# Shared expert's down products moved behind the unit loop, and one of a token tile's one-hot rows moved from GpSimd to ScalarE

**Profile.** How to read it: one execution, slowest core, us unless ns; L and a number is a source line. 1 busy time by engine, 2 the same in 40 slices (tenths; PEclk the granted TensorE clock), 3 DMA queues, 4 the chain that set the end, 5 groups by cost and what they waited for, 6 DMA issues and landing times. The chain is left out here.

```text
span 1232.6 us, 17414 instructions
## 1 busy us (share of the span) xinstructions
PE 971.5 (79%) x5364; PEld 629.4 (51%) x5364; DVE 782.5 (63%) x2247; ACT 519.0 (42%) x1131; POOL 525.2 (43%) x548
## 2 busy tenths in 40 slices
PE   7899889899999998000002989999988889999887
PEld 6666745677777776000001543333332367688565
DVE  6468897255454433366545588888887569877465
ACT  3221366344444443000001546777767462534553
POOL 3110068776666662777774542111111243453000
PEclk9989975899999999555555999999999999999899
DMA  4060160666666665533331741233311300110001
GB/s 156 1 271 18 51 140 16 174 200 192 191 194 192 190 191 162 164 101 97 99 96 52 234 135 49 70 83 74 74 19 25 118 26 27 51 53 1 1 18 51
DMA packets 74521, 125.00 MB, mean 101 GB/s; under 512 B 12282, under 2 KB 52288, under 8 KB 73024
## 3 DMA queue, kind: packets, MB, share of 16 engines
q1 hardware_dynamic: 58944, 81.80, 21.7%
q0 software_dynamic: 15360, 41.96, 12.3%
q10 hardware_dynamic: 128, 0.13, 0.0%
HBM read 83.80 MB, written 35.66 MB: 97 GB/s over the span
## 5 line engine op out<-in xcount | busy, mean ns | idle before, releaser
L1546 POOL DMA_INDIRECT h_t<-modulated_rows,ga_rows x192 | 181.7, 946 | 81.5 <-PE ps L1120 41.1
L2033 DVE CUSTOM_DVE_ANT_0 masked<-ps,causal 128x128 f32<-128x128 f32 (+7 forms) x256 | 181.1, 755 | 40.7 <-PE ps L1832 39.8
L145 PE MATMUL ps<-consts,xn 128*128 128x128 f32 x128 | 19.6, 303 | 185.0 <-PEq L78 104.2
L1558 POOL DMA_INDIRECT big<-expert_rows,slot x128 | 126.0, 985 | 60.4 <-issue 40.5
L2013 ACT ACTIVATE xn<-ps 128x512 f32<-128x512 f32 (+3 forms) x256 | 111.7, 511 | 44.5 <-PE ps L1854 43.6
L1465 DVE SCALAR_TENSOR_TENSOR xn<-big,weights,xn 128x256 f32<-128x256 f32 x128 | 62.4, 488 | 84.1 <-DMA big<-expert_rows,slot 80.1
L145 PEld LDWEIGHTS ps<-consts,xn 128*128 128x128 f32 x128 | 16.5, 158 | 190.0 <-issue 109.9
L1275 ACT COPY h_t<-ps 128x512 f32<-128x512 f32 x96 | 56.3, 586 | 126.4 <-PE ps L1120 126.3
L1162 PE MATMUL ps<-room,rows_b 64*128 x384 | 108.0, 402 | 0.0
L1451 DVE COPY h_t<-ps 128x512 f32<-128x512 f32 x96 | 66.4, 692 | 65.3 <-PE ps L1162 64.5
L1140 PE MATMUL ps<-big,h_t 128*128 x768 | 102.3, 276 | 0.0
(11 more groups left out here) (322 smaller groups left out, 2221.1 us busy)
## 6 DMA issues: line engine op xcount, KB each, us to landing
expert_rows<-h_t SPq DMA_DIRECT2D x96, 256.0 KB, 2.3
qk<-qk_parts SPq DMA_DIRECT2D x72, 128.0 KB, 2.7
big<-in_gu SPq DMA_DIRECT2D x8, 1024.0 KB, 11.4
qk_parts<-parts SPq DMA_DIRECT2D x16, 384.0 KB, 2.6
raw<-in_mlp SPq DMA_DIRECT2D x16, 384.0 KB, 3.1
room<-in_down SPq DMA_DIRECT2D x4, 1024.0 KB, 10.8
h_t<-modulated_rows,ga_rows POOLq DMA_INDIRECT x192
h_t<-qk_parts SPq DMA_DIRECT2D x24, 128.0 KB, 2.8
```

The source lines that it names most:

```text
L1546: nc.gpsimd.indirect_dma_start(xg[:, u % 4, i, :], None, row_dram, bass.IndirectOffsetOnAxis(ap=idxg[:, 2 * u + i:2 * u + i + 1].bitcast(U ...
L1558: nc.gpsimd.indirect_dma_start(yg[:, t % 2, k, :], None, y_dram, bass.IndirectOffsetOnAxis(ap=slots[:, n:n + 1].bitcast(U32), axis=0))\
L2033: nc.vector.tensor_tensor_reduce(masked[:, at % 2, 0:k], ps[:, bank:bank + (k + GW - 1) // GW, :] .rearrange("p a n -> p (a n)")[:, 0:k], ...
```

**Timings so far.**

| Stretch (us from the span's start) | PE busy | DVE busy | ACT busy | POOL busy | granted PE clock |
|---|---|---|---|---|---|
| 172.5 to 188, list | 14.93 | 14.82 | 11.88 | 15.50 | 0.50 |
| 188 to 213, list | 25.00 | 18.33 | 18.15 | 21.16 | 0.50 |
| 213 to 222 | 1.27 | 0.58 | 0.47 | 6.26 | 0.50 |
| 222 to 476, unit loop | 254.00 | 114.88 | 108.54 | 175.46 | 0.99 |
| 476 to 520 | 11.74 | 16.37 | 4.57 | 21.30 | 0.67 |
| 520 to 650, combination | 1.97 | 72.41 | 1.45 | 98.33 | 0.50 |

**Reference program.**

```python
h = _layernorm(x, axis=-1) * (1 + cb) + sb
logits = h @ gate_w.T
topv, topi = jax.lax.top_k(logits, TOP_K)          # TOP_K = 8 of E = 64
rw = jax.nn.softmax(topv, axis=-1)
W = jnp.zeros((N, E)).at[jnp.arange(N)[:, None], topi].set(rw)
gate, up = split(jnp.einsum('nh,eih->nei', h, gu_w))   # I = 64 each
out = jnp.einsum('nei,ehi->nh', silu(gate) * up * W[:, :, None], dp_w)
sh_inter = jax.nn.silu(h @ sh_gate_w.T) * (h @ sh_up_w.T)
sh_out = sh_inter @ sh_down_w.T                    # SI = 64, H = 256
out = out + jax.nn.sigmoid(h @ sh_gate1_w.T) * sh_out
x = x + gb * out
```

**Change tried.** GpSimd now makes three of the eight one-hot rows and ScalarE five. The down products leave the list loop: TensorE makes them behind the last unit, when the banks that they use are free, and ScalarE reads them out behind its last unit. In the place of the wait for all shared outputs, the unit loop starts behind a wait for the shared expert's first activations.

```diff
-            KP = 4
+            KP = 3
...
                     def shared_down(t):
 
                         pe.wait_ge(s_shp, t // 4 + 1)
-                        if t < 4:
-                            pe.wait_ge(s_shs, t + 1)
-                        else:
+                        if t >= 4:
                             pe.wait_ge(s_she, t - 3)
                         nc.tensor.matmul(ps[:, S_BANK0[t % 4], 0:D], sh_in[:, t * P:(t + 1) * P], shdown,
                                          start=True, stop=True).then_inc(s_shd_p, 1)
...
-                    pe.wait_ge(s_shd, 16)
                     for t in range(NT):
...
                         last.then_inc(s_l, 1)
-                        shared_down(t)
...
                     pe.wait_ge(s_regs, 1)
-                    pe.wait_ge(s_she, NT)
+                    pe.wait_ge(s_shs, NG)
...
                             down(u - 3)
+                    pe.wait_ge(s_shd, 16)
+                    pe.wait_ge(s_in, UNITS0)
+                    pe.wait_ge(s_ye, UNITS0)
+                    for t in range(NT):
+                        shared_down(t)
                     first_transposes(pe)
...
                         hits(t)
-                        if t >= 2:
-                            shared_out(t - 2)
-                    shared_out(NT - 2)
-                    shared_out(NT - 1)
                     for i in range(UNITS0 + 2):
...
+                    for t in range(NT):
+                        shared_out(t)
                     act.wait_ge(s_wmod1, 32)
```

**Estimate beforehand.** The prediction took TensorE, with VectorE nearly level, to bound the list before, and VectorE after. The list's 4.4 us, all on the path, with a possible further 1 to 2 us and hidden down products, gave 1229.0 us, range 1225.0 to 1233.5.

**Outcome.** New time over old: 0.9958, so close to no change.

The kernel after takes 1228.89 us in the median of nine runs (1226.56 to 1229.36), the kernel before 1233.81 us in as many (1231.04 to 1235.99). The ratio is 0.9958, with a 95% interval of 0.9945 to 0.997: 3.7 to 6.8 us faster. The profiled execution of the kernel after took 1228.79 us, its span is 1227.1 us.

A forecast was written before the change was run, and what follows sets the result against it.

The forecast's parts named there:

- The term for the list: List loop: VectorE bounds at 2.30 us a tile, list read at about 208.4 instead of 212.86 us, 4.4 us saved.
- the products behind the loop: Behind the last unit: 16 down products at 0.57 us each, about 9 us, shared output ready at about 499 us, hidden.
- the loop's own pace: Unit loop: paced by gathers, should only shift; no size given.
- the danger that the prediction named: Behind the loop: clock falls, products take 1.22 us a tile or 19.5 us, total 1236 us; no separate chance given.

The follow-up runs named there:

- the second comparison: Both kernels run again unchanged: the kernel before took 1231.92 us, the kernel after 1228.36 us, ratio 0.9963 (0.9951 to 0.9975).

**Why the prediction was right.**

The forecast was 1229.0 us, within 0.5% and on the faster side; it was 1228.89 us. The place and the direction were right. The term for the list was mis-sized (4.4 us, by VectorE's pace, where 7.7 us came off), and the statements on the products behind the loop and on the loop's own pace were wrong without showing in the total.

**What bounded the list.** The prediction said that TensorE, with 1.46 us of list products and 1.22 us of a down product at half clock, held a token tile at 2.54 us, with the other engines close behind. Shown: with only the one-hot row moved, the tile stayed at 2.54 us and the time at 1234.51 us against 1233.66 us; where the clock was full for a moment in that kernel, TensorE waited 1.00 us a tile. In three early tiles of the kernel before GpSimd was the bound: they took 2.90, 2.90 and 2.60 us, as TensorE waited for GpSimd's rows, 0.8 us in all.

**The main cause of the gain.** The list between the first tile row and its reading fell from 44.5 to 36.5 us, because a token tile fell from 2.54 to 2.09 us, and it took both halves of the change. With the down products moved alone, GpSimd's four rows held the tile at 2.35 us, the list at 42.5 us and the time at 1232.33 us. With both, TensorE has 0.65 us a tile to spare and ScalarE's five Abs and a Relu set the pace: with half of VectorE's rows and of the list products left out, so that VectorE and GpSimd both wait, the tile still took 2.08 us.

**The mis-sized term.** The prediction took VectorE for the new bound at 2.30 us a tile, its tile time in the kernel before, reckoned 4.4 us, and put another 1 to 2 us as possible if GpSimd ran less. It was 7.7 us at the reading of the list (205.20 against 212.86 us), 8.0 us from the list's own start. VectorE took 27.25 us for its last 14 tiles and not 32.2 us, which is 1.95 us a tile; it was done at 202.30 us and not at 206.9 us, and the last products waited for GpSimd, until 203.64 us. The 2.30 us came from a stretch in which GpSimd's rows lengthen some of VectorE's. The kernel before also holds VectorE's undisturbed pace: 40 rows without a wait in 9.81 us, 1.96 us a tile. That GpSimd made fewer rows is not the reason: with one GpSimd row a tile VectorE's 112 rows took 28.27 us, more than with three. Why the two engines run at one pace or at the other stays open.

**Why the total still fitted.** Of 8.0 us in the list, 4.9 us came out in the median (4.6 us in the second comparison by its ratio). In the first profiles of the two kernels the spans differ by 5.5 us: the list and the gap give 8.4 us, the loop takes back 1.1 us, the last part 1.2 us and all else 0.6 us. None of this is shown to be a cost of the change. The loop took 266.7 and 269.3 us in the kernel before alone. The last part was 1.2 and 1.1 us longer in the two profiles of the kernel after than in those of the kernel before, but 564.1 us, less than in either, with the down products moved alone. In the second profiles the spans differ by 9.4 us.

What varies from run to run is the granted clock. In 40 runs of the kernel before on one chip, time and mean clock go together (correlation -0.87; -0.79 and -0.78 in 23 and 29 runs on two others): 21 runs at 0.898 or more took 1231.7 us in the mean, 19 below 1234.4 us. The kernel after lost 8 us that had been at 0.50, which by itself should lift the mean clock from 0.897 to 0.900; in 19 runs it was 0.897. That points to the clock, but it does not show it, as the mean also counts stretches in which TensorE stands idle or its work is hidden: in the first profiles the clock fell 2.7 us after the start of the last copy of expert rows before the change and 0.5 us after it with the change. Where the missing 3 us went stays open. So that the forecast of 1229.0 us met 1228.89 us so closely is in part luck: a gain that was reckoned too small met a loss that was not reckoned at all.

**Behind the unit loop.** The prediction gave the 16 down products full clock and 9 us, with the shared output 5 us ahead of the gathered rows. In the first profile of the kernel after they had half clock and took 13.99 us, so that the last read-out (until 496.86 us) came 0.1 us behind the gathered rows; in the second the clock was full for the first 2 us, they took 11.81 us, and the shared output was ready 2.2 us ahead of the first combination. This was the danger that the prediction named, the clock falling behind the loop, but at 0.87 us a product and not 1.22: back to back, the products overlap. It cost 0.1 us at most, but twice as much would not fit: with the products made twice the time was 1238.07 us.

**The loop's pace.** The prediction said that the unit loop is paced by gathers. In the kernel after it is TensorE that is busy for 258.00 of 258.00 us there, and GpSimd that waits for it. For the sum only the shift counted, and with all 16 products ahead of the loop, 6.0 us later, the time rose to 1233.78 us.

**What to carry to other kernels.**

Where two engines stand within some per cent of each other, relieve both or neither: alone the two edits brought 0 and 1.3 us, together 4.9 us. Before a busy time is used as the next bound, look in the trace for a stretch in which that engine runs without a wait, compare its pace there (here 1.96 against 2.30 us a tile), and ask which engines lie between the old pace and the new one. Work moved into a wait is free only up to the length of that wait at the clock it will really get: eight products in the gap before the loop cost nothing, 16 took back the whole gain.

**What the runs showed of the hardware.**

- GpSimd and VectorE lengthen each other's rows in the list, though both work on fp16 in SBUF, in one of two ways. While GpSimd stands idle, VectorE's 128x192 rows start 0.24 us apart, and while VectorE waits, GpSimd's 128x128 row takes 0.60 us. In the kernel after, and up to 184.5 us in the kernel before, VectorE keeps its 0.24 us and GpSimd's rows come every 0.73 us. Later in the kernel before, and with the down products moved alone, GpSimd's rows come every 0.58 us and VectorE's every 0.29 us on the average. What decides between the two stays open. It is not the number of GpSimd's rows alone, as both occur in one kernel.
- The Trainium skill (SBUF — State Buffer, SBUF: two separate sides) describes a port pair of the two engines as "an exclusive lock, not a bandwidth split", for VectorE instructions in a two-port mode or with two SBUF inputs. No run here shows in which mode these rows are. They do not block each other for whole instructions: eight VectorE rows and three GpSimd rows one after the other would be 8 x 0.24 + 3 x 0.60 = 3.7 us, and the tile takes 2.09 us.
- Full clock began 3.2 and 4.6 us after the first unit's start in the two profiles of the kernel before (221.7 to 224.9 and 221.6 to 226.2 us), and 5.4 and 4.6 us in those of the kernel after. With eight products in the gap (7.19 us of work) it was 4.2 us, with 16 (14.02 us) 5.8 us. In the list it was 0.50 in most profiles and full for 3 to 7 us in some. The Trainium skill (TensorE: Matmul & The Clock Gate, What's actually happening) says that the ramp is "run-variable" for one and the same kernel; these profiles agree.
- A 1 MB load issued 1 us ahead of the first gather (205.19 and 206.25 us) put the first unit's rows off from 5.5 to 8.4 us behind the reading of the list; issued behind them, it held the second unit's rows for 4.88 us and cost more.
